# Causal masks as TensorE products, constant rows sent tile by tile, and early transposes in a fused attention and feed-forward kernel

### What does this kernel compute?

```python
q, k, v = split(x @ W_attn + b_attn)                       # 16 heads, D = 16
att = softmax(q @ k.T / sqrt(D) + (alibi + causal) * slope)
x = layernorm(x + (att @ v) @ W_proj + b_proj)
h = silu((x @ w1.T) * s1) * ((x @ w2.T) * s2)
h = gelu((h @ w3.T) * s3)                                  # h1
h = gelu((h @ w4.T) * s4)                                  # h2
out = layernorm(x + (h @ w5.T) * s5)
```

### Which lines change?

Diagonal scores get two more products each, which add -1e30 to future positions before the exponential; GpSimd's masking goes. Constant rows for K and Q are sent with each tile's other rows, in more and shorter transfers, and the two halves of a Q tile are issued a unit apart. The rows of ones in K are made in sixteen multiplications, not four copies. The first tile's transposes move to the end of the attention block, into the two banks kept for the projection, and the sum of low bits moves ahead by some steps; a warming activation in the second block is left out. The two blocks share one PSUM tensor.

```diff
-CONST_DMAS = 3 + 2 + 2
+CONST_DMAS = 3
+LOW_SUM_FROM_END = 8
...
-        def load_q(queue, g, c):
-            for half in range(2):
-                if g:
-                    queue.dma_start(Qs[at:at + ALIBI, c]..., dram["alibi_q_rows"][2 * g + half, :, 2 * TB * c:2 * TB * (c + 1)])
+        def load_q(queue, g, c, halves=range(2)):
+            for half in halves:
+                queue.dma_start(Qs[at:at + ALIBI, c]..., dram["alibi_q_rows"][2 * g + half, :, 2 * TB * c:2 * TB * (c + 1)])
...
         def load_k(sp, g, c):
             for half in range(2):
+                if g < 2:
+                    sp.dma_start(Ks[HALF * half:HALF * half + VARIES, g, c]..., dram["alibi_k_rows"][:, 2 * TB * c:2 * TB * (c + 1)])
...
-            sp.wait_ge(alibi_k_copied, DMA)
-            sp.wait_ge(k_ones_ready, 4)
-            load_k_constants(sp, 0, shared.const_loaded)
-            sp.wait_ge(alibi_q_copied, DMA)
-            for half in range(2):
-                sp.dma_start(Qs[HALF * half:HALF * half + ALIBI]..., dram["alibi_q_rows"][half])
...
+                diag = s >= SUB * tb
+                mm = nc.tensor.matmul(psum[:, bank[e], 0:TB - skip], Ks[rows, ...], Qs[rows, tb, slot, skip:TB],
+                                      start=True, stop=not diag)
+                for part in range(2 if diag else 0):
+                    all_rows, queries = slice(HALF * (j % 2), HALF * (j % 2 + 1)), slice(HALF * part, HALF * (part + 1))
+                    mm = nc.tensor.matmul(psum[:, bank[e], queries], mask_cols[all_rows, part], mask_rows[all_rows, part, queries],
+                                          start=False, stop=part == 1)
+                mm.then_inc(scores_ready, 1)
...
-                if s >= SUB * tb:
-                    pe.wait_ge(masked, SUB * (NT * g + tb) + s - SUB * tb + 1)
-                else:
-                    pe.wait_ge(exp_done, 4 * n + 4 + SLOTS)
+                pe.wait_ge(exp_done, 4 * n + 4 + SLOTS)
...
+                if n == NSTEP - LOW_SUM_FROM_END:
+                    sum_low_bits()
             for n in range(NSTEP - LAG, NSTEP):
-                if n == NSTEP - 1:
-                    sum_low_bits()
                 weigh(n)
+            pe.wait_ge(shared.branch_ready, 1)
+            for s in range(SUB):
+                pe.wait_ge(shared.x1_ready, s + 1)
+                for k in range(KC):
+                    mm = nc.tensor.transpose(kept[k]...[:, s * P:(s + 1) * P], shared.x1[:, s, k * P:(k + 1) * P], ident[:])
+            mm.then_inc(shared.turned, 1)
...
-                    load_q(act, 0, q_after[i])
+                    load_q(act, 0, q_after[i], range(1))
+                if i - 1 in q_after:
+                    load_q(act, 0, q_after[i - 1], range(1, 2))
...
             for p in range(2):
-                for n in range(0, NT, NT // 2):
-                    nc.vector.tensor_copy(Ks[:, p, n:n + NT // 2]..., Vs...).then_inc(k_ones_ready, 1)
+                for c in range(NT):
+                    nc.vector.tensor_mul(Ks[:, p, c]..., ones_row, ones_row).then_inc(k_ones_ready, 1)
...
-            def hide_future(n):
-                nc.gpsimd.affine_select(probs[:, first:first + 4, 0:P], ..., fill=0.0, ...).then_inc(masked, 1)
...
-            transpose(0)
             pe.wait_ge(shared.branch_ready, 1)
...
             split_x1T(0)
-            nc.scalar.activation(warm[:], minus_half[:, 0:1], ACT.Silu)
```

More of the change, by code:

```diff
@@ L167, in sb @@
             return ctx.enter_context(nc.sbuf_tensor(name, shape, dt))
-        def ps(name, shape, dt):
-            return ctx.enter_context(nc.psum_tensor(name, shape, dt))
         def sem(name):
@@ L198, in attention @@
         assert len(x_at) == NT and 3 * C <= 2 * TB
-        psum = ps("psum", [P, RINGS + SLOTS, TB], F32)
-        y_psum = ps("y_psum", [P, TB], F32)
+        psum, y_psum = shared.psum[:, 0:RINGS + SLOTS], shared.psum[:, RINGS + SLOTS]
+        assert (NRING - KEPT) % RINGS == SUB // 2
         kept = [psum[:, (NRING - KEPT + b) % RINGS].rearrange("p (s c) -> p s c", c=C) for b in range(KEPT)]
@@ L230, in attention @@
         exp_done = sem("exp_done")
-        masked = sem("masked")
         pv_done = sem("pv_done")
@@ L245, in attention @@
         w3 = shared.w3
-        def load_q(queue, g, c):
-            for half in range(2):
+        def load_q(queue, g, c, halves=range(2)):
+            for half in halves:
                 at = HALF * half
-                if g:
-                    queue.dma_start(Qs[at:at + ALIBI, c].bitcast(F32).rearrange("p s t -> p (s t)"),
-                                    dram["alibi_q_rows"][2 * g + half, :, 2 * TB * c:2 * TB * (c + 1)]).then_inc(q_loaded[c], DMA)
+                queue.dma_start(Qs[at:at + ALIBI, c].bitcast(F32).rearrange("p s t -> p (s t)"),
+                                dram["alibi_q_rows"][2 * g + half, :, 2 * TB * c:2 * TB * (c + 1)]).then_inc(q_loaded[c], DMA)
                 for n, part in enumerate(Q_PART):
@@ L260, in load_k @@
             for half in range(2):
+                if g < 2:
+                    sp.dma_start(Ks[HALF * half:HALF * half + VARIES, g, c].bitcast(F32).rearrange("p s t -> p (s t)"),
+                                 dram["alibi_k_rows"][:, 2 * TB * c:2 * TB * (c + 1)]).then_inc(k_loaded[g][c], DMA)
                 for n, part in enumerate(K_PART):
@@ L264, in load_k @@
                                  ).then_inc(k_loaded[g % 2][c], DMA)
[L266 to L270, removed]
         def load_v(sp, g, c):
@@ L274, in load_v, with k_dmas @@
                          dram["v_ones"][:, SUB * c:SUB * (c + 1), 8 * D * g:8 * D * (g + 1)]).then_inc(v_loaded[c], DMA)
-        K_DMAS = 2 * len(K_PART)
+        def k_dmas(g):
+            return 2 * len(K_PART) * (g // 2 + 1) + 2
         def q_dmas(g):
-            return 2 * len(Q_PART) + 2 * (1 + len(Q_PART)) * g
+            return 2 * (1 + len(Q_PART)) * (g + 1)
         def stored(queue, unit):
@@ L296, in _ @@
                 sp.dma_start(x_at[t], x_src[t]).then_inc(x_loaded[t], DMA)
-            sp.wait_ge(alibi_k_copied, DMA)
-            sp.wait_ge(k_ones_ready, 4)
-            load_k_constants(sp, 0, shared.const_loaded)
-            sp.wait_ge(alibi_q_copied, DMA)
-            for half in range(2):
-                sp.dma_start(Qs[HALF * half:HALF * half + ALIBI].bitcast(F32).rearrange("p n s t -> p (n s t)"),
-                             dram["alibi_q_rows"][half]).then_inc(shared.const_loaded, DMA)
             def store_unit(i):
@@ L323, in _ @@
                     stored(sp, ("qk", t - 1, 2))
+                    if t == 1:
+                        sp.wait_ge(alibi_k_copied, DMA)
+                    sp.wait_ge(k_ones_ready, t)
                     load_k(sp, 0, t - 1)
@@ L327, in _ @@
                     stored(sp, ("qk", last, 2))
+                    sp.wait_ge(k_ones_ready, last + 1)
                     load_k(sp, 0, last)
@@ L332, in _ @@
                 sp.wait_ge(v_stored[b], 2 * DMA * len(range(b, counts["v"], V_SLOTS)))
-            load_k_constants(sp, 1, shared.far_loaded)
+            sp.wait_ge(k_ones_ready, 2 * NT)
             for c in range(NT):
@@ L410, in ring_entry @@
                 if (u, slots[0], half, c) == (0, 0, 0, 0):
-                    if g == 1:
-                        pe.wait_ge(shared.far_loaded, 2 * DMA)
                     pe.wait_ge(q_loaded[tb], q_dmas(g) * DMA)
-                    pe.wait_ge(k_loaded[g % 2][tb], K_DMAS * DMA * (g // 2 + 1))
+                    pe.wait_ge(k_loaded[g % 2][tb], k_dmas(g) * DMA)
                 w, diag = blocks * P, c == tb
@@ L444, in score @@
                     pe.wait_ge(exp_done, before[e] + 1 + SLOTS)
-                nc.tensor.matmul(psum[:, bank[e], 0:TB - skip],
-                                 Ks[rows, g % 2, s // SUB, slot, (s % SUB) * P:(s % SUB + 1) * P],
-                                 Qs[rows, tb, slot, skip:TB], start=True, stop=True).then_inc(scores_ready, 1)
+                diag = s >= SUB * tb
+                mm = nc.tensor.matmul(psum[:, bank[e], 0:TB - skip],
+                                      Ks[rows, g % 2, s // SUB, slot, (s % SUB) * P:(s % SUB + 1) * P],
+                                      Qs[rows, tb, slot, skip:TB], start=True, stop=not diag)
+                for part in range(2 if diag else 0):
[3 more added lines that the diff above has]
+                mm.then_inc(scores_ready, 1)
             def weigh(n):
@@ L528, in _ @@
                     project_first(project_at[n])
+                if n == NSTEP - LOW_SUM_FROM_END:
+                    sum_low_bits()
             for n in range(NSTEP - LAG, NSTEP):
-                if n == NSTEP - 1:
-                    sum_low_bits()
                 weigh(n)
+            pe.wait_ge(shared.branch_ready, 1)
+            for s in range(SUB):
+                pe.wait_ge(shared.x1_ready, s + 1)
+                for k in range(KC):
```

(34 more changed lines are left out.)

### Where does the old version spend its time?

How to read it: one execution, slowest core, us unless ns; L and a number is a source line. 1 busy time by engine, 2 the same in 40 slices (tenths; PEclk the granted TensorE clock), 3 DMA queues, 4 the chain that set the end, 5 groups by cost and what they waited for, 6 DMA issues and landing times. The chain is left out here.

```text
span 2292.5 us, 36677 instructions
## 1 busy us (share of the span) xinstructions
PE 2233.8 (97%) x13794; PEld 1252.6 (55%) x13794; DVE 1712.8 (75%) x2851; ACT 1452.6 (63%) x2851; POOL 231.4 (10%) x382
## 2 busy tenths in 40 slices
PE   6999999999999999999999999998999999999998
PEld 3444444444444444444444444433888888888887
DVE  3878999998899998999998899972543643643642
ACT  3337888787788786778877788887443443443442
POOL 4441000101000001010011100010000000000000
PEclk9999999999999998999998999998999999999999
DMA  7753000007100012000013200013100100100000
GB/s 219 244 177 90 13 13 13 19 25 252 49 20 21 15 37 61 24 24 18 18 42 104 90 6 6 6 57 127 57 10 27 37 9 27 37 9 27 9 10 10
DMA packets 72867, 118.03 MB, mean 51 GB/s; under 512 B 11745, under 2 KB 37089, under 8 KB 72497
## 3 DMA queue, kind: packets, MB, share of 16 engines
q1 hardware_dynamic: 63232, 102.68, 14.4%
q10 hardware_dynamic: 7440, 12.85, 1.7%
q0 software_dynamic: 2048, 0.56, 0.1%
HBM read 79.84 MB, written 48.30 MB: 56 GB/s over the span
## 5 line engine op out<-in xcount | busy, mean ns | idle before, releaser
L634 DVE TENSOR_REDUCE x<-psum 128x1 f32<-128x512 f32 (+3 forms) x2176 | 1311.5, 667 | 163.1 <-PE psum L423 88.9
L600 ACT ACTIVATE probs<-psum 128x512 f32<-128x512 f32 (+3 forms) x2304 | 1115.1, 573 | 295.3 <-PE psum L445 288.6
L445 PE MATMUL psum<-Qs,Ks 54*128 54x512 f32 (+3 forms) x2304 | 826.6, 448 | 3.1 <-ACT w_early L564 1.4
L420 PE MATMUL psum<-Ks,Qs 52*128 52x512 f32 (+3 forms) x2304 | 751.4, 420 | 6.4 <-DVE x L634 3.1
L445 PEld LDWEIGHTS psum<-Qs,Ks 54*128 54x128 f32 x2304 | 379.5, 188 | 578.9 <-ACT probs L600 545.0
L465 PE MATMUL y_psum<-probs,Vs 128*32 128x512 f32 (+3 forms) x4608 | 583.9, 579 | 10.7 <-POOL probs L696 9.3
L420 PEld LDWEIGHTS psum<-Ks,Qs 52*128 52x128 f32 x2304 | 374.6, 188 | 83.1 <-DVE x L634 57.4
L987 PE MATMUL hid_psum<-hid_hi,Ks 128*128 128x512 f32 x1024 | 403.1, 394 | 0.0
L987 PE MATMUL hid_psum<-hid_lo,Ks 128*128 128x512 f32 x1024 | 401.3, 392 | 0.0
L1133 DVE TENSOR_TENSOR hid_lo<-full_f,hid_hi 128x512 fp32r<-128x512 f32 x192 | 135.9, 708 | 260.8 <-ACT hid_hi L1062 259.8
L1060 ACT ACTIVATE full_f<-hid_psum,scales 128x512 f32<-128x512 f32 x128 | 88.0, 688 | 303.2 <-PE hid_psum L987 303.1
(11 more groups left out here) (104 smaller groups left out, 1128.1 us busy)
## 6 DMA issues: line engine op xcount, KB each, us to landing
parts_dram<-w_early SPq DMA_DIRECT2D x32, 512.0 KB, 3.8
Ks<-parts_dram SPq DMA_DIRECT2D x192, 64.0 KB, 2.8
Qs<-parts_dram SPq DMA_DIRECT2D x144, 64.0 KB
yT_dram<-acc ACTq DMA_DIRECT2D x32, 256.0 KB, 2.6
Ks<-ffn_w_copy_dram SPq DMA_DIRECT2D x16, 512.0 KB, 11.3
Vs<-v_ones_dram SPq DMA_DIRECT2D x24, 256.0 KB, 2.9
yT<-yT_dram SPq DMA_DIRECT2D x32, 128.0 KB
sums<-yT_dram SPq DMA_DIRECT2D x32, 128.0 KB
```

The source lines that it names most:

```text
L420: mm = nc.tensor.matmul(psum[:, r % RINGS, at:at + w], Qs[rows, tb, slot, u * P:(u + 1) * P], Ks[rows, g % 2, c, slot, 0:w], start=True, s ...
L445: nc.tensor.matmul(psum[:, bank[e], 0:TB - skip], Ks[rows, g % 2, s // SUB, slot, (s % SUB) * P:(s % SUB + 1) * P], Qs[rows, tb, slot, ski ...
L600: nc.scalar.activation(probs[:, e % PSLOTS, 0:TB - skip], psum[:, bank[e], 0:TB - skip], ACT.Exp).then_inc(exp_done, 1)
L634: nc.vector.reduce_max(chunk_max[:, tb, half, slots[0]:slots[-1] + 1, u, c], psum[:, r % RINGS].rearrange("p (s k) -> p s k", s=len(slots) ...
```

### What were the times without the change?

| what | value |
|---|---|
| time of the profiled execution | 2294.18 us |
| its span in the trace | 2292.5 us |
| granted clock of TensorE, mean | 0.981 |
| TensorE, busy in the span | 2233.8 us (97%) |
| VectorE, busy in the span | 1712.8 us (75%) |
| ScalarE, busy in the span | 1452.6 us (63%) |
| GpSimd, busy in the span | 231.4 us (10%) |
| 800 to 1200 us: TensorE, VectorE, ScalarE busy | 396.29, 365.06, 314.23 us |

### Did it help?

New time over old: 0.9965, so close to no change.

The changed kernel took 2289.76 us (median of 20 runs, 2286.04 to 2293.24) against 2296.29 us before (median of 20 runs). The ratio is 0.9965, with a 95% interval of 0.9953 to 0.9977: faster by 0.35%, about 8 us by the ratio and 6.5 us by the medians. The forecast was 2284 us.

What follows compares the result with a forecast made beforehand. Small transfers and GpSimd's subtraction were taken to bound the prologue, VectorE (365 of 400 us) the attention loop, transposes to precede the first layer at the seam. 8 + 2 + 2 = 12 us off 2295.4 gives about 2284 us, between 2268 and 2302.

Steps and rivals of the forecast that it cites:

- Prologue: Start of the kernel: stores start near 15 us, not 20.08; 8 us off TensorE's stall and GpSimd's blocked subtractions.
- the 9.67 us stall: Prologue: TensorE stands until 36.39 us because ScalarE waits for the first store, issued behind the long constant rows.
- Loop: Attention loop: 9.3 us of TensorE's waits for GpSimd's masks go, about 7 us of mask products show; net 2 us off.
- Seam: Between attention and second block: transposes of 1.94 us made earlier, leaving only the splitting of the result; 2 us off.
- The way to the other side: 128 diagonal steps: masks add 0.2 us or more each, about 26 us against 21 saved, some 2301 us; slower 0.17.

### Why was the prediction right in sign, and where its terms were off?

The forecast was 12 us off, of which 8 in the prologue, 2 in the loop and 2 at the seam, to 2284 us. Measured were 6.5 us by the medians and 8 us by the ratio, to 2289.76 us. The main cause of the gain is two-fold. Moving the masks to TensorE, with which its clock no longer falls in the loop, is worth about 9 us (2298.77 us with the masks on GpSimd again, 2289.76 us with the change), and the new order of the prologue about 6.6 us (2296.33 us with the old one). What kept the gain down is a loss of about 7 us in the second block: with one spare word put back, and no instruction added, the kernel took 2282.6 us.

- **Prologue, 8 us forecast.** The mechanism held: the first store is issued 4.5 us earlier and lands 2.7 us after its issue, the 9.67 us stall is gone, and the first maxima start 12.2 us earlier. The added row transfers had been put at sixteen; up to the first sums 44 are issued, against 6 before. It was said that VectorE works off the maxima and so passes an earlier start on. That failed in part, since VectorE then stood 6.59 us for TensorE, which waited by way of ScalarE for the store of a V tile. With the old prologue put back alone the kernel took 5.1 us more by the spans and 6.6 us more by the medians. Which part of the new prologue makes this was not isolated.
- **Loop, 2 us forecast.** It was held that 9.3 us of waits go and some 7 us of mask products show. That step failed in its price: the products cost 10.4 us in 72 of the 128 diagonal steps, 0.14 us a step, net of the waits that went. What GpSimd's masks had cost was more too, and by a way that the forecast did not have: GpSimd's queue held up TensorE about a change of group, and TensorE's clock then often went down to 1.2 GHz, at the longest for some 15 us. With the masks on GpSimd the stretches around the changes of group cost 15.0 us more (8.0 + 1.7 + 5.3). The net up to the last copy of sums is 3.6 us (from -1.1 to +2.5) in the two traces; that it comes near the forecast's 2 us is luck. The mean clock tells the two apart: 0.981 in both kernels with GpSimd's masks, 0.990 or 0.991 in all four with the mask products.
- **Seam, 2 us forecast.** The stretch from the last copy of sums to the first layer became 5.6 us shorter (9.15 to 3.60), but the transposes account for 1.0 us only. With the masks on GpSimd again the wait at the barrier is 4.50 us, with mask products 0.87 us. The forecast had left the wait of 5.13 us as it was. That GpSimd, whose masks end its part of the block, is late at the barrier fits this: in both traces with its masks, its first instruction behind the barrier has 5.89 us of idle time before it. What fills that time was not isolated.
- **Second block, nothing forecast.** This is the term that was missing. Leaving out the warming activation took its one-word target out of SBUF, the hidden tiles moved by 32 bytes, and each of the 2,048 products that stream them takes 0.2333 us, not 0.2289 us. The stretch from the first layer to the end went from 695.4 to 701.6 us, and with the spare word it is 694.2 us.
- **The way to the other side** was that masks lengthen the chain in every diagonal step by 0.2 us or more and outweigh 21 us of savings. (The forecast's own terms give 8 + 9.3 + 2 = 19.3 us.) It came in with 0.14 us a step inside the groups and was met by the clock that no longer falls.

The terms make up the result: about 6 us of prologue, 3.6 us of loop, 3.6 us at the barrier and 1.0 us of transposes, less 7 us in the second block, give about 7 us. They are rough, as the loop's term is the difference of two executions; the medians with one part put back give 9.0 + 6.6 + 1.6 - 7.2 = 10.0 us. The forecast came near because a loss that it did not have stood against gains at the barrier and from the clock that it did not have either.

### What carries over to other kernels?

Before a small wait is priced by its own length, look at the granted clock behind it: a wait of 1.16 us stood at the start of 15 us at half clock, though not every such wait did. An earlier start is worth what the next shared resource lets through, so follow it to the first wait after it. When an allocation goes, see which tiles move, and compare the spacing of products that read them before and after: here one word left out cost about 7 us.

### What did the runs show of the hardware?

- A matmul of 128x512 that streams a tile 32 bytes past a multiple of 64 in each partition started every 0.2333 us, and every 0.2289 us with the tile at a multiple of 64, at a granted clock of 1.00. Products that had the tiles as weights went the other way, 7.67 to 7.47 us for 64. The first layer's tiles, 32 past a multiple of 64 in both kernels, gave 0.233 us in both. Other offsets were not tried.
- Multiplications for the ones do not free GpSimd: its first eight subtractions took 17.60 us, 2.2 us each, while VectorE's sixteen multiplications ran, and 1.26 us afterwards. The Trainium skill, SBUF — State Buffer, section Who interferes with whom, says that a VectorE instruction with two SBUF inputs contends with a GpSimd instruction that reads SBUF, and the trace agrees. The two took turns. In the kernel before, two subtractions beside the long copies had taken 3.1 and 3.3 us, and the third, without them, 1.3 us.
- The first four stores of 512 KB took 13.3 us (median) from issue to landing when they were issued behind transfers of long constant rows, and 2.7 us when these rows came later in short pieces. With the old prologue put back it was 13.5 us. That the rows ahead made the difference was not isolated.
